# Cross-attention with routed experts: the tail of each group step reordered, and the expert tile loop written out

## What was changed

In the tail, TensorE's order becomes: V projection of blocks 0 and 1, transpose of the row maxima, turning back of head blocks 0, 1 and 2, V projection of block 2, turning back of block 3, router logits, transpose of the normalised output, V projection of block 3, output projection. The output projection runs over channel half 0 for all four blocks as soon as that half's low part is there, and then over half 1. VectorE does the LayerNorm row statistics of the later group (four `bn_stats`, then `bn_aggr`) in the tail and not in chunks 10 to 14, normalises head blocks in parts of three and one, and reads the logits after that and not before. Within the chunks, routing starts at chunk 3 and not 0, the statistics of the second LayerNorm one chunk later, the ranks and the transposes of x2 one chunk later. The 96 expert tiles are written out on TensorE, ScalarE and VectorE, with one word of four expert numbers loaded before every fourth tile.

```diff
-        RANKS_AT = 10
-        X2_AT = {11: 1, 13: 0}
+        ROUTE_AT = 3
+        RANKS_AT = 11
+        X2_AT = {12: 1, 14: 0}
...
-            words, held = load_words(0, BODY // PACK), {}
-            for t in range(-lead, BODY):
-                fstep(tiles(known(t), words, 0, held))
-            with eng.Fori(1, TILES // BODY - 1) as it:
-                words, held = load_words(it * (BODY // PACK) + (-1), BODY // PACK + 1), {}
-                for u in range(BODY):
-                    fstep(tiles(looped(it, u), words, -1, held))
-            first = (TILES - BODY) // PACK - 1
-            words, held = load_words(first, BODY // PACK + 1), {}
-            for t in range(TILES - BODY, TILES + 4):
-                fstep(tiles(known(t), words, first, held))
+            for t in range(-lead, TILES + 4):
+                if experts and 0 <= t < TILES and t % PACK == 0:
+                    words[t // PACK] = load_row(eng, 0, t // PACK, 1, E ** PACK - 1)[0]
+                fstep(tiles(t))
...
 (VectorE, in the chunks)
-                    if f.real() and c < GB:
-                        v_.bn_stats(st2[:, c, :], x2[:, f.par, c, 0:D]).then_inc(s_["ln2_st"], 1)
-                    if f.real() and c == GB:
+                    if f.real() and 1 <= c <= GB:
+                        v_.bn_stats(st2[:, c - 1, :], x2[:, f.par, c - 1, 0:D]).then_inc(s_["ln2_st"], 1)
+                    if f.real() and c == GB + 1:
...
-                    if r.real() and c < 6:
-                        route(r, c)
+                    if r.real() and 0 <= c - ROUTE_AT < 6:
+                        route(r, c - ROUTE_AT)
...
-                    if nxt.real() and 10 <= c < 14:
-                        x_stats(c - 10)
...
-                    if nxt.real() and c == 14:
-                        stats_2(st1, mv1, "ln1_st", "ln1_mv", nxt, 0)
-                if f.real():
-                    logits(f)
 (VectorE, in the tail)
+                if nxt.real():
+                    dve.wait_ge(x_in[nxt.par], nxt.halved(16, 16))
+                    wait(dve, s_["xn_done"], nxt.count(1))
+                    for b in range(GB):
+                        x_stats(b)
+                    stats_2(st1, mv1, "ln1_st", "ln1_mv", nxt, 0)
...
-                    for half in range(2):
-                        for b in (2 * half, 2 * half + 1):
+                    for part in ((0, 1, 2), (3,)):
+                        for b in part:
...
+                if f.real():
+                    logits(f)
 (TensorE, in the tail)
+                if a.real():
+                    if g.real():
+                        pe.wait_ge(s_["exp_done"], g.count(CHUNKS, CHUNKS))
+                    elif p.real():
+                        wait(pe, s_["v_done"], p.count(2, 2))
+                    values(0)
+                    values(1)
+                if n1.real():
+                    max_t(n1, a, f)
                 if g.real():
                     wait(pe, s_["s_max"], CHUNKS * GROUPS if not n1.real() else n1.count(CHUNKS, CHUNKS))
                     heads_back(0)
                     heads_back(1)
+                    heads_back(2)
+                if a.real():
+                    values(2)
+                if g.real():
+                    heads_back(3)
...
-                    pe.wait_ge(s_["at_lo"], g.count(2, 2))
...
-                    for b in range(GB):
-                        tok = slice(b * P, (b + 1) * P)
-                        last = split_matmul(M[b // 2][:, (b % 2) * D:(b % 2) * D + D],
-                                            [(at[:, i, t, tok], wo_s[:, j, t, :]) for t in range(KT) for i, j in THREE])
+                    for t in range(KT):
+                        pe.wait_ge(s_["at_lo"], g.count(2, t + 1))
+                        for b in range(GB):
+                            tok = slice(b * P, (b + 1) * P)
+                            for n, (i, j) in enumerate(THREE):
+                                last = t_.matmul(M[b // 2][:, (b % 2) * D:(b % 2) * D + D], at[:, i, t, tok], wo_s[:, j, t, :],
+                                                 start=(t == 0 and n == 0 and b % 2 == 0),
+                                                 stop=(t == KT - 1 and n == 2 and b % 2 == 1))
```

More of the change, by code:

```diff
@@ L285, in tiles_schedule, with tiles @@
         def tiles_schedule(eng, fstep, lead, experts=(), scale=1):
-            def tiles(at_, words, first, held):
+            words, held = {}, {}
+            def tiles(t):
                 def get(d):
-                    t = at_(d)
-                    if t is None:
+                    j = t + d
+                    if not 0 <= j < TILES:
                         return None
-                    j = t[3]
                     if d in experts and j not in held:
-                        word = words[j // PACK - first]
-                        held[j] = eng.snap(((word >> (5 * (j % PACK))) & (E - 1)) * scale)
-                    return (t[0], t[1], t[2], held.get(j))
-                return get
[L302 to L315, removed]
-            words, held = load_words(0, BODY // PACK), {}
-            for t in range(-lead, BODY):
-                fstep(tiles(known(t), words, 0, held))
-            with eng.Fori(1, TILES // BODY - 1) as it:
-                words, held = load_words(it * (BODY // PACK) + (-1), BODY // PACK + 1), {}
-                for u in range(BODY):
-                    fstep(tiles(looped(it, u), words, -1, held))
-            first = (TILES - BODY) // PACK - 1
-            words, held = load_words(first, BODY // PACK + 1), {}
-            for t in range(TILES - BODY, TILES + 4):
-                fstep(tiles(known(t), words, first, held))
+                        held[j] = eng.snap(((words[j // PACK] >> (5 * (j % PACK))) & (E - 1)) * scale)
+                    return (j, j % NG, j // NG, held.get(j))
+                return get
+            for t in range(-lead, TILES + 4):
+                if experts and 0 <= t < TILES and t % PACK == 0:
+                    words[t // PACK] = load_row(eng, 0, t // PACK, 1, E ** PACK - 1)[0]
+                fstep(tiles(t))
         @block.sync
@@ L923, in step @@
                         rank_post(r, c - RANKS_AT - 1)
-                    if nxt.real() and c == 10:
-                        dve.wait_ge(x_in[nxt.par], nxt.halved(16, 16))
-                        wait(dve, s_["xn_done"], nxt.count(1))
-                    if nxt.real() and 10 <= c < 14:
-                        x_stats(c - 10)
                     if f.real() and c - 1 in X2_AT:
@@ L1219, in step @@
                         x2_t(a, f, r, X2_AT[c])
-                if n1.real():
-                    max_t(n1, a, f)
                 def heads_back(b):
@@ L1228, in heads_back, with values @@
                     last.then_inc(s_["o_ready"], 1)
+                def values(b):
+                    tok = slice(b * P, (b + 1) * P)
+                    last = split_matmul(ST[b // 2][:, (b % 2) * D:(b % 2) * D + D],
+                                        [(ys[:, j, tok], wv_s[:, i, t, :]) for i, t, j in
+                                         ((0, 0, 0), (1, 0, 0), (0, 0, 1), (0, 1, 2), (1, 1, 2))])
+                    if b % 2:
+                        last.then_inc(s_["v_ready"], 1)
+                if a.real():
[7 more added lines that the diff above has]
+                    max_t(n1, a, f)
                 if g.real():
@@ L1268, in step @@
                 if a.real():
-                    values(1)
+                    values(3)
                 if g.real():
-                    pe.wait_ge(s_["at_lo"], g.count(2, 2))
                     if f.real():
@@ L1278, in step @@
                         pe.wait_ge(s_["m_done"], n1.count(1, 1))
-                    for b in range(GB):
-                        tok = slice(b * P, (b + 1) * P)
-                        last = split_matmul(M[b // 2][:, (b % 2) * D:(b % 2) * D + D],
-                                            [(at[:, i, t, tok], wo_s[:, j, t, :]) for t in range(KT) for i, j in THREE])
-                        if b % 2:
-                            last.then_inc(s_["y_ready"], 1)
+                    for t in range(KT):
+                        pe.wait_ge(s_["at_lo"], g.count(2, t + 1))
+                        for b in range(GB):
+                            tok = slice(b * P, (b + 1) * P)
+                            for n, (i, j) in enumerate(THREE):
+                                last = t_.matmul(M[b // 2][:, (b % 2) * D:(b % 2) * D + D], at[:, i, t, tok], wo_s[:, j, t, :],
+                                                 start=(t == 0 and n == 0 and b % 2 == 0),
+                                                 stop=(t == KT - 1 and n == 2 and b % 2 == 1))
+                            if t == KT - 1 and b % 2:
+                                last.then_inc(s_["y_ready"], 1)
             schedule(step)
```

## The program it belongs to

```python
# x: (64, 128, 256) tokens, ctx: (64, 128, 192) context, f32
def xattn(xn, y):                       # 16 heads of 16 channels
    q = heads(xn @ wq + bq); k = heads(y @ wk + bk); v = heads(y @ wv + bv)
    p = softmax(q @ k.T / sqrt(16))     # 128 x 128 per head and batch
    return merge(p @ v) @ wo + bo
x = x + tanh(g0) * xattn(layernorm(x), ctx)
def moe(xn):                            # 32 experts, hidden size 64, one expert per token
    e = argmax(xn @ router_w.T + router_b)
    return relu(relu(xn @ w1[e] + b1[e]) @ w2[e] + b2[e])
out = x + tanh(g1) * moe(layernorm(x))
```

## Where the time went without the edit

| what | value |
|---|---|
| time, median of 3 runs | 849.4 us (847.15 to 853.08) |
| profiled execution, its own time | 849.87 us |
| span of the profile | 848.1 us |
| PE (TensorE matmuls) busy | 648.6 us (76%) |
| DVE (VectorE) busy | 568.3 us (67%) |
| ACT (ScalarE) busy | 471.0 us (56%) |
| POOL (GpSimd) busy | 460.6 us (54%) |
| mean granted TensorE clock, of full speed | 0.879 |
| chain that ended last | PE 33%; DVE 29%; issue 19%; POOL 11%; ACT 4% |

### Profiler output for the unedited kernel

One profiled execution on the slowest core, in us unless ns is written; L12 is line 12 of the kernel. 1 busy time (PEld: TensorE's weight loads), 2 busy tenths in 40 slices (PEclk: granted clock), 3 DMA queues, 4 the chain that ended last, 5 costly groups with the idle time before them and its releaser, 6 DMA issues.

```text
span 848.1 us, 22923 instructions
## 1 busy us (share of the span) xinstructions
PE 648.6 (76%) x7430; PEld 388.4 (46%) x7431; DVE 568.3 (67%) x1575; ACT 471.0 (56%) x997; POOL 460.6 (54%) x690
## 2 busy tenths in 40 slices
PE   0557889888888889788888898898414578889792
PEld 0223455454554555545645545545313345455551
DVE  3236577778769678677686777574454487979692
ACT  4232666665566466555664665455104378879692
POOL 4443644674755766657547663434331265657474
PEclk9976899999999999999999999769757588979596
DMA  4497774664755746737657457001025443435340
GB/s 119 130 193 164 180 169 137 152 143 152 170 144 165 175 129 173 172 105 175 143 154 176 121 117 154 28 26 53 27 101 160 127 135 114 146 111 147 106 116 0
DMA packets 77860, 110.48 MB, mean 130 GB/s; under 512 B 11558, under 2 KB 64443, under 8 KB 74688
## 3 DMA queue, kind: packets, MB, share of 16 engines
q1 hardware_dynamic: 70080, 92.23, 43.5%
q0 software_dynamic: 7680, 16.93, 5.7%
HBM read 70.68 MB, written 42.27 MB: 133 GB/s over the span
## 4 chain that ended last, share of the span: by engine, by line
PE 33%; DVE 29%; issue 19%; POOL 11%; ACT 4%; DMA 2%; POOLq 1%; SPq 1%; ACTq 0%
PE M L1198 18%; DVE mx L836 10%; POOL out L611 7%; DVE xt L865 6%; PE S L1099 4%; PE AV L1121 4%; DVE ot L946 2%; DVE st L823 2%; DVE st L907 2%; PE S L1227 2%; POOL carry_p L484 2%; DMA w2r<-w 2%; DVE x L959 1%; PE S L1266 1%; PE M L1132 1%
## 5 line engine op out<-in xcount | busy, mean ns | idle before, releaser
L836 DVE TENSOR_REDUCE mx<-S 128x4 f32<-128x512 f32 x256 | 173.8, 681 | 52.9 <-PE S L1099 52.4
L664 ACT ACTIVATE pt<-ST 128x512 f32<-128x512 f32 x256 | 150.8, 600 | 57.9 <-PE ST L1105 55.4
L1099 PE MATMUL S<-kstk,qstk 48*128 48x128 f16 x1024 | 106.4, 229 | 36.9 <-DVE mx L836 32.8
L1121 PE MATMUL AV<-pt,v 128*18 128x128 f32 x2048 | 107.8, 290 | 4.1 <-ACT pt L664 4.1
L1099 PEld LDWEIGHTS S<-kstk,qstk 48*128 48x128 f16 x1024 | 60.7, 98 | 107.8 <-DVE mx L836 66.1
L1105 PE MATMUL ST<-qstk,kstk 49*128 49x128 f16 x1024 | 105.4, 227 | 0.5 <-ACT pt L664 0.5
L484 POOL TENSOR_TENSOR carry_p<-zero_e 128x1 f32<-128x1 f32 x97 | 22.6, 233 | 150.1 <-DVE posi L858 84.8
L1198 PE MATMUL ST<-qs,w1s 128*128 128x128 f16 x576 | 68.5, 245 | 9.6 <-issue 5.6
L1304 PE MATMUL S<-ident,yin 128*128 128x128 f32 x192 | 45.2, 323 | 38.4 <-DVE yin L1023 25.9
L765 ACT CAST qs<-S 128x256 f16<-128x256 f32 x96 | 35.7, 372 | 67.3 <-PE S L1304 64.9
L590 POOL DMA_INDIRECT expert_rows<-x,posi x64 | 63.3, 989 | 17.2 <-issue 17.2
(11 more groups left out here) (184 smaller groups left out, 1503.6 us busy)
## 6 DMA issues: line engine op xcount, KB each, us to landing
x<-expert_rows SPq DMA_DIRECT2D x96, 130.0 KB, 2.1
xin<-x SPq DMA_DIRECT2D x16, 512.0 KB, 6.8
yin<-ctx_t SPq DMA_DIRECT2D x16, 512.0 KB, 7.6
q_image<-qs SPq DMA_DIRECT2D x64, 128.0 KB
k_image<-ks SPq DMA_DIRECT2D x64, 128.0 KB
qstk<-q_image SPq DMA_DIRECT2D x32, 256.0 KB, 5.1
kstk<-k_image SPq DMA_DIRECT2D x32, 256.0 KB, 7.6
xres<-x SPq DMA_DIRECT2D x16, 512.0 KB, 5.4
```

Source lines behind the costliest of these rows:

```text
L664: a_.activation(pt[:, c % NPT, :], ST[c % 2][:], ACT.Exp, scale=0.25 / (WS * WS)).then_inc(s_["exp_done"], 1)
L836: v_.reduce_max(mx[:, b, CH * cc:CH * cc + CH], S[(c + 1) % 2][:].rearrange("p (h t) -> p h t", h=CH), X).then_inc(s_["s_max"], 1)
L1099: last = t_.matmul(S[(c + 1) % 2][:, cols], qstk[row:row + STACK, n1.tri, hp, tok], kstk[row:row + STACK, n1.tri, hp, tok], start=True, st ...
L1121: last = t_.matmul(AV[b % 2][32 * i:32 * i + VW, cc * P:(cc + 1) * P], v[:, g.tri, h:h + VW], pt[:, c % NPT, i * P:(i + 1) * P], start=Tru ...
```

## Measured

The kernel now needs 7.1% less time.

The changed kernel takes 787.07 us (median of 10 runs, 782.02 to 789.7); the kernel before takes 847.54 us (840.16 to 853.08). The ratio is 0.9291, 95% interval 0.9262 to 0.9319: 7.1% faster, where 828 us (813 to 847) had been predicted. A ratio compares the fast executions of the two kernels alone and a median takes all of them, so the two can differ a little. VectorE's, ScalarE's and GpSimd's busy times moved by at most 6.7 us, while TensorE's fell from 648.6 to 622.9 us, for the same work.

What follows compares the result with a forecast made beforehand. Attention was taken as bound by VectorE in the chunks and TensorE in the tail. About 1.4 us a step over some 15 steps (20 us) and 5 us from experts gave 824 us; 4 us given back made 828 us, range 813 to 847.

Steps and rivals of the forecast that it cites:

- a few tenths more: Chunks: routing moves from chunks where VectorE leads to chunks where TensorE does, gaining a few tenths of a us.
- The granted clock is full in both: Attention part: the clock granted was taken as full in the chunks and in the tail.
- Row statistics, 1.0 us a step: Chunks: some 1.8 us of VectorE work leaves; with TensorE's 18.11 us near, 1.0 us a step gained.
- Tail order, 0.4 us a step: Tail: V projection fills TensorE's first hole, output projection by halves starts about 0.8 us sooner; net 0.4 us.
- Experts, 5 us: Expert part: three heads of 4.08 us empty TensorE, 12 us in all, give way to 24 single loads; 5 us gained.
- up to 0.6 us: Expert part: one single load costs up to 0.6 us, only part of it hidden behind the other engines.
- The way to slower, by 1 us a load: Experts: each load stalls TensorE and ScalarE 1 us, freed VectorE time becomes waits; about 861 us; slower by over 1%: 0.10.
- Giving back 4 us through GpSimd: Before the next step: GpSimd's later scatters and xn leave little slack, so 4 us are given back.

## Looking back

### Why the prediction was right in direction and wrong in size

The kernel got faster for the reason that was argued, too much VectorE work in the chunks, but the prediction expected 21 us and 60.5 us came. The main cause of the outcome is the part to which it gave "a few tenths more": within the chunks of a step, routing starts three chunks later, and the second LayerNorm's statistics, the ranks and the x2 transposes one chunk later. These four moves alone took the kernel from 847.75 to 813.3 us (ratio 0.9592, 0.9549 to 0.9636). With all of the change but them, the ratio to before was 0.97 and not 0.9291. That is some 35 us both ways.

**Routing by "a few tenths": the step that failed.** The prediction gave this move a few tenths of a us a step, and its sum, 1.0 and 0.4 us a step, left even those out. The reason given was right, VectorE leads in the first chunks and TensorE in the middle ones, but the waits weren't added up. VectorE waited 0.27, 0.59 and 0.51 us for scores in the middle chunks of a step, and with the move only 0.20 us was left. A further 0.6 us, the low part of x2, went behind the last row maximum into the tail. Steps then took about 30.7 us, against 32.44 for a clean one before.

**"The granted clock is full in both": wrong for most steps.** It was read in one stretch of chunks (0.99) and one tail (1.00), while the mean of the whole profile was 0.879. Of the eleven steps from the first full tail on, nine had a fall to half clock. A step of 33.94 us had clock 0.95 and one of 32.44 us had 1.00, so a fall costs about 1.5 us and nine of them some 13 us, of 42.8 us that these steps lost in the whole change. That is TensorE at 1.2 GHz and not at 2.4 GHz for about 3.4 us. Eight of the nine came just behind the early chunks, where in one case TensorE had been busy 1.25 of 2.60 us, waiting for VectorE's row maxima. With the four pieces moved it was busy for 1.97 us in the thinnest such stretch there, and these falls were gone. The last chunks were as thin before (1.37 of 2.60 us), and with routing alone moved eight falls came behind them. The row statistics that left them brought TensorE to 2.24 us there in the whole change, and its eleven steps have no fall at all. The Trainium skill, page "TensorE: Matmul & The Clock Gate", section "Part 1: The HAM clock gate", says that the clock's gate goes by how busy the engine was of late; by that rule, the traces agree in their direction. Why one step falls and the next does not stays open: a step of 32.44 us had the same thin early chunks (1.17 of 2.60 us) and no fall. Repeating V products in three of the early chunks moved about half of the falls to the end of the chunks (ratio 0.9895, 0.9798 to 0.9991). The clock's share is taken from steps with and without a fall in one trace, and no run changed the clock alone.

**Row statistics, 1.0 us a step: right in number by luck.** Moved alone they gave 1.0 us a step and 15 us in all (ratio 0.9819, 0.9769 to 0.9869). The argument was that 1.8 us leave VectorE but TensorE's 18.11 us of work in the chunks would become the limit. VectorE stayed the limit, all of the 1.8 us came off, and 0.67 us was lost again because `pick<-lg,lmax`, a routing operation of VectorE, now met a GpSimd subtraction and took 1.01 instead of 0.34 us. In the whole change the routing move takes that operation out of the way (0.27 us). The chunks of a step went from 21.60 to 18.50 us, with VectorE busy in 18.18 and TensorE in 17.58 of them: only the parts together brought TensorE near to the limit.

**Tail order, 0.4 us a step: right.** Alone it shortened the tail by 0.36 us and a clean step by 0.5 us, 10 us in all (ratio 0.9878, 0.9832 to 0.9925), part of it in the last steps. The 0.5 us is what was left beside a loss: `pick<-pick,rank_e` met a GpSimd subtraction and took 0.83 us instead of 0.27. In the whole change the tail is 0.5 us longer (11.20 against 10.70 us), since the statistics and the low part sit in it, and the output projection starts 0.5 us sooner after the second transpose, not 0.8.

**Experts, 5 us: right, by about the argued way.** Written out alone, the expert tiles gave 6.6 us between the medians and by the ratio, 0.9946 (0.9898 to 0.9994), 0.5 to 8.6 us. TensorE's three empty stretches of 4.1 to 4.3 us at the heads of 24 tiles were gone. In their place it stood idle 0.41 to 0.55 us at every fourth tile, where a word is loaded, 9.0 us in all in 20 waits. That bears out the prediction's "up to 0.6 us" a load, of which only part hides: 12.5 us saved less 9.0 leave 3.5, against the 5 counted. That these waits are the loads goes by their places; no run took the loads away. The way to slower, by 1 us a load, did not occur.

**Giving back 4 us through GpSimd: wrong as it was put.** GpSimd's later scatters cost nothing that shows in the whole change. GpSimd matters through collisions instead. With the routing operations moved and nothing else, the kernel took 851.53 us, no gain (ratio 0.9986, 0.9951 to 1.0021), as `hots<-hot,sign_e`, the last routing operation, started under GpSimd's addition of the residual's bias and took 2.15 us instead of 0.28, until that addition ended. With the second LayerNorm's statistics one chunk later as well, GpSimd's addition comes after it: the operation took 0.35 us in the mean, a clean step 31.44 and not 33.23 us, and the kernel 826.26 us (ratio 0.9679, 0.9598 to 0.9759). The step lost just what the operation lost. So a one-chunk delay that looks like bookkeeping decides whether the move of routing gains anything. When the addition was put elsewhere in GpSimd's order, the kernel took 850.89 us, and `pick<-pick,rank_e` met it in two of the 16 groups, with 1.84 us in one of them, and `pick<-lg,lmax` in eleven. The Trainium skill, page "SBUF — State Buffer", section "SBUF: two separate sides", says that VectorE and GpSimd share a pair of SBUF ports under an exclusive lock, and that a VectorE operation with two SBUF inputs waits for the whole of a GpSimd instruction that reads SBUF and started first; by that rule, the traces agree: all three operations read two SBUF tiles and ended within 0.2 us of GpSimd's, and a row maximum, which reads PSUM, kept its 0.68 us under the same addition.

The ratios of the four parts alone add up to 7.65% (4.08 + 1.81 + 1.22 + 0.54), the whole is 7.1%, so no gain or loss between the parts shows beyond the intervals.

### What to carry to other kernels

In a software pipeline with a fixed order on each engine, sum the leading engine's waits chunk by chunk within one step, and move small operations from chunks where it leads to chunks where it waits; here 1.2 us of waits and 0.6 us of work put behind the last row maximum, with the clock falls that went with them, outweighed the parts of the change that look large. Before moving a VectorE operation with two SBUF inputs, look at what GpSimd runs at its new place: a 0.28 us operation became 2.15 us here. And read the granted clock of ten steps, not of one.

### What the runs showed of the hardware that had not been expected

- VectorE operations with two SBUF inputs were held until a GpSimd operation on SBUF ended: `hots<-hot,sign_e` 2.15 us instead of 0.28 beside a 2.36 us addition, `pick<-lg,lmax` 1.01 instead of 0.34 beside a 1.16 us subtraction, `pick<-pick,rank_e` 1.84 instead of 0.27 beside a 2.39 us addition.
- Beside GpSimd's four `xn<-x` operations (2.2 us together) `hots` took only 0.39 us.
- TensorE's clock fell for about 3.4 us behind chunks in which it was busy 1.25 of 2.60 us, in waits of about 1.0 us and less, and a step with a fall was 1.5 us longer. Over the eleven steps such falls were in nine before, and in none after. With the first thin stretch of a step filled and the last one not, eight falls came behind the last one.
- With one word loaded before every fourth expert tile, TensorE stood idle 0.41 to 0.55 us at each; seven words at one loop head had cost 4.1 to 4.3 us.
